# A product-key scoring loop: where cosine, pair weight and tail are computed

**Profiler page.** How to read it: one execution, slowest core, us unless ns; L and a number is a source line. 1 busy time by engine, 2 the same in 40 slices (tenths; PEclk the granted TensorE clock), 3 DMA queues, 4 the chain that set the end, 5 groups by cost and what they waited for, 6 DMA issues and landing times. The chain is left out here.

```text
span 2696.7 us, 55736 instructions
## 1 busy us (share of the span) xinstructions
PE 2006.1 (74%) x16858; PEld 1507.0 (56%) x16858; DVE 1607.2 (60%) x6019; ACT 1376.8 (51%) x2616; POOL 1035.1 (38%) x747
## 2 busy tenths in 40 slices
PE   0005799962587776577877777659989999999999
PEld 0002355532346665344444444358878888888888
DVE  6988477766639997366666666585333333333346
ACT  0016599963466664376777677533233343433332
POOL 4001899975209997534433433024500000000054
PEclk9999599986697887688888889869999999999999
DMA  9913787740510000799999999501256666666633
GB/s 376 419 50 127 204 217 217 210 148 0 165 47 1 0 0 12 211 298 277 279 268 264 271 266 293 183 16 56 86 227 219 228 235 234 226 218 219 229 101 107
DMA packets 255666, 485.95 MB, mean 180 GB/s; under 512 B 30386, under 2 KB 135219, under 8 KB 242483
## 3 DMA queue, kind: packets, MB, share of 16 engines
q1 hardware_dynamic: 237874, 413.17, 48.5%
q0 software_dynamic: 17664, 71.32, 7.8%
HBM read 337.05 MB, written 147.32 MB: 180 GB/s over the span
## 5 line engine op out<-in xcount | busy, mean ns | idle before, releaser
L2377 POOL DMA_INDIRECT m_y<-m_y_sorted,m_slots x64 | 63.9, 998 | 668.8 <-issue 668.8
L2542 DVE SCALAR_TENSOR_TENSOR mb_full<-mb_u,mb_sg 128x512 f32<-128x512 f32 x152 | 105.3, 692 | 305.3 <-ACT mb_sg L2515 305.3
L1942 ACT ACTIVATE a_prob<-a_neg,a_nmax 128x256 f32<-128x256 f32 x512 | 233.3, 509 | 5.5 <-PE a_tp L1863 4.2
L512 PE MATMUL mb_g<-mb_xt,mb_wgu 128*128 128x256 f16 x1824 | 225.2, 274 | 8.1 <-DMA mb_wgu<-m_w_parts 5.5
L512 PE MATMUL mb_u<-mb_xt,mb_wgu 128*128 128x256 f16 x1824 | 224.5, 273 | 0.0
L869 ACT ACTIVATE a0a_prob<-a0a_neg,a0a_nmax 128x128 f32<-128x128 f32 (+1 forms) x512 | 202.4, 448 | 36.8 <-DVE a0a_nmax L928 20.3
L2025 DVE CUSTOM_DVE_ANT_0 a_neg<-a_sc,a_pos 128x256 f32<-128x256 f32 x512 | 191.9, 419 | 27.8 <-issue 25.7
L512 PE MATMUL mb_y<-mb_wdn,mb_act 128*128 128x256 f16 x1824 | 205.2, 273 | 0.0
L1863 PE MATMUL a_tp<-a_identf,a_prob 128*128 128x128 f32 x1024 | 183.5, 306 | 22.9 <-ACT a_prob L1942 22.7
L512 PEld LDWEIGHTS mb_g<-mb_xt,mb_wgu 128*128 128x128 f16 x1824 | 178.8, 98 | 29.6 <-issue 5.7
L512 PEld LDWEIGHTS mb_u<-mb_xt,mb_wgu 128*128 128x128 f16 x1824 | 178.8, 98 | 21.0
(11 more groups left out here) (384 smaller groups left out, 5013.4 us busy)
## 6 DMA issues: line engine op xcount, KB each, us to landing
mb_wgu<-m_w_parts SPq DMA_DIRECT2D x38, 2048.0 KB, 8.8
a_pos<-a_raw SPq DMA_DIRECT2D x256, 257.0 KB, 5.0
a_pos<-a_pos SPq DMA_DIRECT2D x256, 256.0 KB, 4.8
emb_ring<-in_table SPq DMA_DIRECT2D x58, 866.5 KB, 10.7
mb_wdn<-m_w_parts SPq DMA_DIRECT2D x38, 1024.0 KB, 5.7
a0a_raw<-in_m_w POOLq DMA_DIRECT2D x24, 1024.0 KB, 8.2
m_w_parts<-a0a_part POOLq DMA_DIRECT2D x24, 1024.0 KB, 5.4
m_x_sorted<-f0q_zero SPq DMA_DIRECT2D x1, 9728.0 KB, 31.0
```

Source lines behind the costliest of these rows:

```text
L512: last = pe.matmul(out, stationary(s, k), moving(m, k), start=j == 0, stop=j == len(pairs) - 1)
L1942: last = act.activation(prob[v % 2][:, t * T:(t + 1) * T], neg[v % 4][:, t * T:(t + 1) * T], ACT.Exp, bias=nmax[v % 4][:, t:t + 1], scale= ...
L2542: dve.scalar_tensor_tensor(full[j % 2][:, :, :], pu[j % 2][:, :, :], 1.0 / WSCALE, sg[j % 2][:, :, :], ALU.mult, ALU.mult).then_inc(a_done, 1)
```

**Old kernel.**

- median of 3 runs: 2693.01 us (2692.95 to 2698.37)
- the profiled execution: 2698.37 us, span 2696.7 us
- busy, whole span: PE 2006.1 us (74%), DVE 1607.2 us (60%), ACT 1376.8 us (51%), POOL 1035.1 us (38%)
- first square and last addition to h of this stage: 799.1 us, 1073.6 us

**Computes.**

```python
def _L0_ffn_ref(hidden_states, Wq, bq, bn_gamma, bn_beta, sub_key0, sub_key1, expert_down, expert_up):
    ...                                  # H = 8, DIMS = (32, 32), TOPK = 16, DTK = 4
    q = (hidden_states @ Wq + bq).reshape(B, S, H, QD)
    ...                                  # batch norm of q with bn_gamma, bn_beta
    q0 = _l2norm(q[..., :HALF])
    q1 = _l2norm(q[..., HALF:])
    k0 = _l2norm(sub_key0)
    k1 = _l2norm(sub_key1)
    s0 = jnp.einsum('bshq,kq->bshk', q0, k0)
    s1 = jnp.einsum('bshq,kq->bshk', q1, k1)
    ts0, ti0 = jax.lax.top_k(s0, DTK)
    ts1, ti1 = jax.lax.top_k(s1, DTK)
    comb_s = (ts0[..., :, None] + ts1[..., None, :]).reshape(B, S, H, DTK * DTK)
    comb_i = (ti0[..., :, None] * DIMS[1] + ti1[..., None, :]).reshape(B, S, H, DTK * DTK)
    top_s, pos = jax.lax.top_k(comb_s, TOPK)
    idx = jnp.take_along_axis(comb_i, pos, axis=-1)
    w = jax.nn.softmax(top_s, axis=-1)
    down = expert_down[idx]              # 256 experts; idx up to 1023, clipped by the gather
    up = expert_up[idx]
    eh = jnp.einsum('bshkd,bsd->bshk', down, hidden_states)
    eh = jax.nn.gelu(eh, approximate=False)
    return jnp.einsum('bshko,bshk->bso', up, eh * w)

h = _L0_tok_ref(x, L0_tok_weight)                                    # x: 16 x 256 token ids, h: 16 x 256 x 256
h = h + _L0_attn_ref(_layernorm(h), ...)
h = h + _L0_ffn_ref(_layernorm(h), ...)                              # the change is in this stage
h = h + _L1_attn_ref(_layernorm(h), ...)
h = h + _L1_ffn_ref(_layernorm(h), ...)                              # 7 routed experts and a shared one
```

**Change tried.** The cosine is now formed by VectorE, as it takes the scores out of PSUM into `s36` times `rnorm`, and ScalarE's copy of the scores is gone. GpSimd multiplies all kept exponentials by their segment's share (`wt`), and forms `prod` from `wt` alone; `head`, `both` and `rest` are gone. `tail` is one column for all heads, summed by VectorE from `wt` one step later than before, ahead of that step's cosine. The exponential reads `s36`, and ScalarE's order in a step is exponential, root, squares. The constants that mark slots outside the range of cosines are 9 and -9.

```diff
--- before.py
+++ after.py
@@ -1247,7 +1247,7 @@
         with ExitStack() as ctx:
             room = Room(nc, ctx, "f0s")
             PAD = PK + TOP
-            SENT, GONE = 3e38, -3e38
+            SENT, GONE = 9.0, -9.0
             HALF = PH // 2
             qn = [room.sb(f"qn{i}", [P, PG, P]) for i in range(2)]
             sq = [room.sb(f"sq{i}", [P, PG, P]) for i in range(2)]
@@ -1255,16 +1255,13 @@
             ninv = [room.sb(f"ninv{i}", [P, SEG]) for i in range(2)]
             rnorm = [room.sb(f"rnorm{i}", [P, SEG]) for i in range(2)]
             s36 = [room.sb(f"s36_{i}", [P, SEG, PAD]) for i in range(2)]
-            cosine = [room.sb(f"cosine{i}", [P, SEG, PK]) for i in range(2)]
             top8 = room.sb("top8", [P, SEG, 8])
             left = room.sb("left", [P, SEG, PAD])
             kept = [room.sb(f"kept{i}", [P, SEG, PK]) for i in range(2)]
             total = room.sb("total", [P, SEG])
-            share = room.sb("share", [P, SEG])
-            rest = room.sb("rest", [P, PH])
-            both = [room.sb(f"both{i}", [P, PH]) for i in range(2)]
-            tail = [room.sb(f"tail{i}", [P, PH]) for i in range(2)]
-            head = [room.sb(f"head{i}", [P, PH, PE_TOP]) for i in range(2)]
+            share = [room.sb(f"share{i}", [P, SEG]) for i in range(2)]
+            wt = [room.sb(f"wt{i}", [P, SEG, PK]) for i in range(2)]
+            tail = [room.sb(f"tail{i}", [P, 1]) for i in range(2)]
             prod = [room.sb(f"prod{i}", [P, PH, PE_TOP, PK]) for i in range(2)]
             coefT = [room.sb(f"coefT{i}", [P, EC, P]) for i in range(2)]
             ps_n = room.ps("n", [P, SEG])
@@ -1274,13 +1271,11 @@
             ps_o = room.ps("o", [P, C])
             sq_ready, n_ready, n_clamped, ninv_ready, rnorm_ready = (
                 room.sem(n) for n in ("sq_ready", "n_ready", "n_clamped", "ninv_ready", "rnorm_ready"))
-            qn_ready, s_ready, s36_ready, cos_ready, e_ready = (
-                room.sem(n) for n in ("qn_ready", "s_ready", "s36_ready", "cos_ready", "e_ready"))
+            qn_ready, s_ready, s36_ready, e_ready = (room.sem(n) for n in ("qn_ready", "s_ready", "s36_ready", "e_ready"))
             sent_ready, topped, sealed, struck = (room.sem(n) for n in ("sent_ready", "topped", "sealed", "struck"))
-            kept_ready, totalled, share_ready, both_ready, rest_ready, tail_ready = (
-                room.sem(n) for n in ("kept_ready", "totalled", "share_ready", "both_ready", "rest_ready", "tail_ready"))
-            head_ready, prod_ready, tail_in, sum_ready, t_ready = (
-                room.sem(n) for n in ("head_ready", "prod_ready", "tail_in", "sum_ready", "t_ready"))
+            kept_ready, totalled, share_ready, wt_ready, tail_ready = (
+                room.sem(n) for n in ("kept_ready", "totalled", "share_ready", "wt_ready", "tail_ready"))
+            prod_ready, tail_in, sum_ready, t_ready = (room.sem(n) for n in ("prod_ready", "tail_in", "sum_ready", "t_ready"))
             c_ready, o_ready, o_taken = (room.sem(n) for n in ("c_ready", "o_ready", "o_taken"))
             block = ctx.enter_context(nc.Block())
             LAG = 5
@@ -1288,6 +1283,15 @@
             @block.scalar
             def _(act):
                 def step(s, u, has):
+                    if has(2):
+                        wait(act, s36_ready, s - 1)
+                        wait(act, kept_ready, s - 3)
+                        act.activation(ps_e[u][:, :, :], s36[u][:, :, 0:PK], ACT.Exp).then_inc(e_ready, 1)
+                    if has(1):
+                        v = 1 - u
+                        wait(act, ninv_ready, s)
+                        wait(act, s36_ready, s - 2)
+                        act.activation(rnorm[v][:, :], ninv[v][:, :], ACT.Sqrt).then_inc(rnorm_ready, 1)
                     if has(0):
                         wait(act, n_ready, s - 1)
                         wait(act, s_ready, s - 1)
@@ -1295,17 +1299,6 @@
                                        scale=qa[:, 0:1]).then_inc(sq_ready, 1)
                         act.activation(qn[u][:, :, :], qT[:, :, bass.ds(s * P, P)], ACT.Identity, bias=qa[:, 1:2],
                                        scale=qa[:, 0:1]).then_inc(qn_ready, 1)
-                    if has(1):
-                        v = 1 - u
-                        wait(act, ninv_ready, s)
-                        wait(act, cos_ready, s - 2)
-                        act.activation(rnorm[v][:, :], ninv[v][:, :], ACT.Sqrt).then_inc(rnorm_ready, 1)
-                        wait(act, s_ready, s)
-                        wait(act, struck, s - 2)
-                        act.copy(s36[v][:, :, 0:PK], ps_s[v][:, :, :]).then_inc(s36_ready, 1)
-                        wait(act, cos_ready, s)
-                        wait(act, kept_ready, s - 2)
-                        act.activation(ps_e[v][:, :, :], cosine[v][:, :, :], ACT.Exp).then_inc(e_ready, 1)
                 steps(act, NT, LAG, step)
 
             @block.tensor
@@ -1339,33 +1332,24 @@
                         last.then_inc(o_ready, 1)
                 steps(pe, NT, LAG, step)
 
-            def halves(i):
-                w4 = kept[i][:, :, :].rearrange("p (h two) k -> p h two k", two=2)
-                return w4[:, :, 0, :], w4[:, :, 1, :]
-
             @block.gpsimd
             def _(pool):
                 def step(s, u, has):
-                    if has(1):
-                        v = 1 - u
-                        wait(pool, s36_ready, s)
-                        wait(pool, rnorm_ready, s)
-                        wait(pool, e_ready, s - 2)
-                        pool.tensor_tensor(cosine[v][:, :, :], s36[v][:, :, 0:PK],
-                                           rnorm[v][:, :].unsqueeze(2).to_broadcast([P, SEG, PK]), ALU.mult).then_inc(cos_ready, 1)
                     if has(2):
-                        w0, w1 = halves(u)
+                        w4 = wt[u][:, :, :].rearrange("p (h two) k -> p h two k", two=2)
+                        w0, w1 = w4[:, :, 0, 0:PE_TOP], w4[:, :, 1, :]
                         shape = [P, PH, PE_TOP, PK]
-                        wait(pool, both_ready, s - 1)
-                        pool.tensor_tensor(head[u][:, :, :], w0[:, :, 0:PE_TOP],
-                                           both[u][:, :].unsqueeze(2).to_broadcast([P, PH, PE_TOP]), ALU.mult).then_inc(head_ready, 1)
-                        wait(pool, head_ready, s - 1)
+                        wait(pool, share_ready, s - 1)
+                        wait(pool, tail_ready, s - 3)
+                        pool.tensor_tensor(wt[u][:, :, :], kept[u][:, :, :], share[u][:, :].unsqueeze(2).to_broadcast([P, SEG, PK]),
+                                           ALU.mult).then_inc(wt_ready, 1)
+                        wait(pool, wt_ready, s - 1)
                         wait(pool, t_ready, s - 3)
-                        pool.tensor_tensor(prod[u][:, :, :, :], head[u][:, :, :].unsqueeze(3).to_broadcast(shape),
+                        pool.tensor_tensor(prod[u][:, :, :, :], w0.unsqueeze(3).to_broadcast(shape),
                                            w1.unsqueeze(2).to_broadcast(shape), ALU.mult).then_inc(prod_ready, 1)
                         wait(pool, prod_ready, s - 1)
                         wait(pool, tail_ready, s - 1)
-                        last_e = prod[u][:, :, PE_TOP - 1, PK - 1]
+                        last_e = prod[u][:, 0, PE_TOP - 1, PK - 1:]
                         pool.tensor_tensor(last_e, last_e, tail[u][:, :], ALU.add).then_inc(tail_in, 1)
                         wait(pool, tail_in, s - 1)
                         pool.tensor_tensor(prod[u][:, 0:HALF, :, :], prod[u][:, 0:HALF, :, :], prod[u][:, HALF:, :, :],
@@ -1375,8 +1359,6 @@
             @block.vector
             def _(dve):
                 def step(s, u, has):
-                    if has(2):
-                        wait(dve, s36_ready, s - 1)
                     if has(1):
                         v = 1 - u
                         wait(dve, n_ready, s)
@@ -1384,7 +1366,20 @@
                         wait(dve, n_clamped, s)
                         wait(dve, rnorm_ready, s - 2)
                         dve.reciprocal(ninv[v][:, :], nmax[:, :]).then_inc(ninv_ready, 1)
+                    if has(3):
+                        v = 1 - u
+                        wait(dve, wt_ready, s - 2)
+                        wait(dve, tail_in, s - 4)
+                        w0 = wt[v][:, :, :].rearrange("p (h two) k -> p h two k", two=2)[:, :, 0, PE_TOP:]
+                        dve.tensor_reduce(tail[v][:, :], w0, AX.XY, ALU.add).then_inc(tail_ready, 1)
                     if has(2):
+                        wait(dve, s_ready, s - 1)
+                        wait(dve, rnorm_ready, s - 1)
+                        wait(dve, e_ready, s - 3)
+                        dve.tensor_tensor(s36[u][:, :, 0:PK], ps_s[u][:, :, :],
```

(15 more changed lines are left out.)

**After the run.** Run time went up by 1.5%.

The changed kernel takes 2736.89 us, median of 4 runs (2733.89 to 2738.85), against 2694.61 us before; the ratio is 1.0154, 95% interval [1.0137, 1.0172]. It is slower by 42 us, where +33 us were forecast (2726 against 2693 us), and 0.9 us above the end of the forecast range. Run again beside the experiments it took 2730.01 against 2692.26 us, 1.0141 [1.0118, 1.0163], +38 us. The profiled executions have spans of 2731.8 and 2696.7 us.

What follows compares the result with a forecast made beforehand. VectorE was taken to set the scoring stage's pace: +0.54 us of work and about 0.5 us of stall, 1.05 us a tile, over 32 tiles +34 us, giving 2726 us (1.2% slower). Range 2709 to 2736 us.

Steps and rivals of the forecast that it cites:

- VectorE, not GpSimd, sets the pace: Product-key scoring stage: VectorE works 7.82 us between reciprocals of the totals; GpSimd's five operations take about 7.5 us and wait.
- the other way that the prediction weighed: Scoring stage: GpSimd sets the pace, its 0.3 us less a tile makes 10 us faster, 2683 us; chance of faster 0.06.
- the tail sum stalls about 0.5 us on the weighting: VectorE, scoring stage: tail sum waits for GpSimd's weighting, which waits for the reciprocal; about 0.5 us stays a stall.
- three small operations less save VectorE 0.44 us: VectorE, scoring stage: losing the sum of the rest and two 8-column products saves 0.44 us together.
- ScalarE's exponential comes in time: ScalarE, scoring stage: the exponential directly follows the new product and comes in time, behind 2.6 us of striking out.
- the growth of the period, put at 1.05 us: Scoring stage, each tile: 0.54 us more VectorE work and about 0.5 us of stall lengthen the period by 1.05 us.
- the product out of PSUM: VectorE, scoring stage: forming the 512-column cosine product out of PSUM adds about 0.69 us a tile.
- The row maxima: VectorE, scoring stage: they start at about 909.5 us instead of 908.39; no change in their own length was counted.
- The sum itself: From the reciprocal's end at 907.31: hand-over 0.1, weighting 1.05, hand-over 0.1, tail 0.29, product 0.69 us; maxima at about 909.5.
- The tail sum, put at 0.29 us: VectorE, scoring stage: a new tail sum of 192 columns takes about 0.29 us a tile.
- The two hand-overs, put at 0.1 us each: Scoring stage: reciprocal to GpSimd's weighting, and weighting to VectorE's tail sum, about 0.1 us each.
- The stage was to grow by 34 us: Scoring stage: 1.05 us more for each tile, over 32 tiles, makes +34 us.

**Why the direction was right and the size too small.**

**The cause.** In the scoring stage VectorE sets the pace, and the change gives it more to do and something to wait for. A tile takes 9.16 us instead of 7.98, and the stage's last addition to h starts 37.3 us later; the whole kernel is 42 us slower (38 us in a second comparison). The main cause is the cosine product on VectorE, +0.95 us a tile; the tail sum, placed where it has to wait for GpSimd, adds 0.74 us, and the smaller weight operations give 0.52 us back. Each part is the difference of two measured kernels, and they add up to 1.17 of the 1.18 us:

| part | measured by | us for each tile |
|---|---|---|
| the cosine product on VectorE instead of GpSimd | the kernel before with only that part (and ScalarE's new order without the copy): 7.98 to 8.93 | +0.95 |
| one weighting on GpSimd and one tail sum, instead of `head`, `both`, `rest` and an 8-column tail | the change with its tail sum behind the row maxima, 8.41, against 8.93 | -0.52 |
| the tail sum ahead of the cosine, where it waits for GpSimd's weighting | the change as it stands, 9.15, against 8.41 | +0.74 |

**The prediction said that VectorE, not GpSimd, sets the pace: right.** With one more 512-column product on GpSimd in each tile (1.05 us) the period of the changed kernel stayed at 9.16 us, and GpSimd's idle time ahead of the weighting shrank from 1.75 to 0.61 us. With only the cosine taken off GpSimd, and put on VectorE, the kernel became slower, by 0.95 us a tile. So the other way that the prediction weighed, a faster kernel by the 0.3 us a tile that GpSimd loses, was closed.

**It said that the tail sum stalls about 0.5 us on the weighting: right.** The changed kernel's list of waits has 17.7 us in 32 times in front of the tail sum, 0.55 us each, for a weighting that starts 0.16 us behind the reciprocal (903.90 + 0.25 to 904.31) and takes 1.05 us. With the tail sum moved behind the row maxima 0.9 us of these waits are left, and the kernel is 20.8 us faster (2709.2 against 2730.0 us). That is more than the stall: ahead of the cosine the tail sum also held up the product by 0.27 us, and in its new place it partly fills a gap of 0.24 us in front of `coefT`.

**It said that three small operations less save VectorE 0.44 us: right.** From the reciprocal to the addition to h it is now 904.07 - 903.90 = 0.17 us, where it was 907.68 - 907.06 = 0.62 us. ScalarE's exponential comes in time as well, as forecast: it ends at 906.97 us in the step shown, and VectorE needs it at 911.56.

**The step that failed: the growth of the period, put at 1.05 us.** It was 1.18 us; the mechanism was right, and the size too small.

- The term that was mis-sized is the product out of PSUM. It was put at its busy time, 0.69 us. It is busy 0.68 us, but from its start to the row maxima, which read what it has just written, it is 0.78 us (905.66 to 906.44), and in the kernel before with the cosine alone moved it made the way from the reciprocal of the norms to the maxima 0.85 us longer. That is some 0.1 us a tile more than its busy time, about 3 us in all.
- The row maxima behind it were put at no change. From their start to the memset behind them they take 1.67 us instead of 1.60, in each kernel with the cosine on VectorE: about 2 us in all. Why was not tried.
- The sum itself lost some: its chain of steps puts the maxima at 909.5 us instead of 908.39, 1.11 us later, but the growth was written down as 1.05 us, from 0.54 us of work and "about 0.5" of stall. It also read one step, where the reciprocal stands 1.33 us ahead of the maxima; the mean over the stage is 1.46 us.
- The tail sum, put at 0.29 us, was not the shortfall. It is busy 0.35 us, but the product does not read its result and starts 0.27 us behind its start. The two hand-overs, put at 0.1 us each, were 0.16 and 0.03 us.

The stage was to grow by 34 us and grew by 37.

**What the whole time added.** The range ended at 2736 us and the median was 2736.89, so the mis-sized stage and 5 us from elsewhere carried it out together. A second comparison of the same two kernels gave 38 us and 2730.01 us, inside the range: so the 0.9 us by which the range was missed lie within that scatter. The 5 us aren't in the profiled executions, whose spans differ by only 35.1 us; the one before took 3.8 us more than its kernel's median, the one of the changed kernel 3.4 us less. The second attention stage, with the same code in every kernel, took between 602 and 621 us in these profiles; in the longest its granted clock was 0.85, against 0.88 in the kernel before. The clock alone does not order them: 608 us at 0.88 stand beside 602 us at 0.87. Whether it was this stage that was longer in the timed runs of the first comparison is not shown, and the cause of the 5 us stays open.

The Trainium skill (Perfetto Trace Analysis, "Optimization Strategy") advises to look, on the engine whose time one wants to bring down, for the gaps between its slices and for the semaphore that ends each. Here that reading gives the second cause directly: a gap of 0.33 to 0.88 us, mostly 0.40 or 0.58, in front of the tail sum in each tile, ended by GpSimd's weighting. The busy shares of the whole span would not have shown it, with VectorE at 60% before and 59% after.

**What to carry to other kernels.**

Before work is moved between two engines, find out which one sets the pace in that stage: moving 1.05 us from GpSimd to VectorE cost 0.95 us a tile, although GpSimd's own copy of the operation was the slower one. When the pacing engine has to read a result of another, put the operation that reads it late, behind work that does not need it; here moving one 0.35 us operation down by a few lines gave back 0.74 us of 9.15. Count an operation on the pacing engine by the distance from its start to the next start, not by its busy time: the product, busy 0.68 us, held up the maxima behind it by 0.78 us, and the tail sum, busy 0.35 us, held up the product by 0.27 us.

**What the runs showed of the hardware that was not expected.**

The product of 512 columns with a broadcast operand took 1.05 us on GpSimd and, with the scores read from PSUM, 0.68 us on VectorE. The Trainium skill (GPSIMD Engine Reference, "Elementwise — side-by-side cycle accounting") measures a `tensor_tensor` addition of 2048 fp32 columns at 4497 ns on GpSimd. Here GpSimd's product of 2048 columns, both inputs broadcast, took 3635 ns; for this form the measurement decides.

On VectorE an operation that needs nothing of the one ahead started 0.08 us before that one's end (reciprocal 903.90 + 0.25, addition to h 904.07). The sum of the kept exponentials, which waits for them, started 0.03 us behind their end (911.56 + 0.69, then 912.28), and the row maxima, which wait for the product and for one more semaphore, 0.10 us behind its end (905.66 + 0.68, then 906.44). Whether the second semaphore makes the difference was not tried.

The addition to h, the same instruction on the same shape, has a median of 374 ns in the changed kernel and 424 ns in the kernel before and with the cosine alone moved. It follows a reciprocal in the first and a small product in the others; that this is the reason was not tried.

A stage whose code no kernel changed took 602 to 621 us in these profiles, under a granted clock of 0.85 to 0.88, and the whole time of one and the same kernel moved by up to 17 us between executions (2727.19 to 2743.85 us). The periods inside the changed stage repeated within 0.03 us.
